# Bounds-checked gathers in a graph-attention loop: padding indices point past the table

## The chip, the cores and the metric

One core of a Trainium2 chip runs the whole program, one launch. The metric is the device time of that launch in microseconds, smaller is better. TensorE is called PE, VectorE DVE, ScalarE ACT, GpSimd POOL and SyncE SP, as in the profile.

## The reference, cut to what matters

A small graph network on 6250 nodes of width 256: attention over the edges, a mixture of experts, a second graph layer, and routed experts. The change lies in the first part. The edge list has 206,250 entries (200,000 drawn ones in both directions and a loop for each node), and each node attends over its own edges:

```
q = (h @ Wq + bq).reshape(n, HEADS, HEAD_DIM) * scaling
k = (h @ Wk + bk).reshape(n, HEADS, HEAD_DIM)
v = (h @ Wv + bv).reshape(n, HEADS, HEAD_DIM)
s = jnp.einsum('ehd,ehd->eh', q[row], k[col])
m = jax.ops.segment_max(s, row, num_segments=n)
p = jnp.exp(s - m[row])
denom = jax.ops.segment_sum(p, row, num_segments=n)
attn = p / denom[row]
out = jax.ops.segment_sum(attn[:, :, None] * v[col], row, num_segments=n)
return out.reshape(n, HIDDEN) @ Wo + bo
```

For every edge the key and value row of its other end is needed. The kernel keeps both in one table in DRAM, `kv_table`, 6400 rows of 520 float32 (2080 bytes), and gathers rows from it.

## The kernel before, in words

**Stages ahead of the loop.** The edges are sorted by row. `part_tables` (from L570) cuts each node's run of edges into parts of at most 128 edges, and ranks all parts by their number of quads (groups of four edges), the longest first; the ranks are laid out as 63 blocks (`NSORT`) of 128 parts, a part to a partition. Parts of size zero have the last ranks. `parts.sorted_size` holds the size of each ranked part, `parts.first_edge` where its edges begin. A block has as many quads as its first, largest part. `parts.line` says for each of the 480 steps of the loop (`QUADS`) which block and which offset in it comes next; a step past the last quad of the last block is given block 62 and the last offset, 124 (`offset` is capped at 31 quads, `block_of` at 62).

**`edge_lists` (from L855).** For each block b POOL gathers the block's queries (L895) and 128 edge ends a part (L899, 63 times each), and ACT turns these ends from int32 to int16 into `ends_at` (L907). Beside it DVE writes `edge_masks`: a large number where an entry lies beyond its part's size. The stage ends with a barrier of all engines (L887).

**`attend` (from L974)** is the loop of 480 steps. Step q of each engine:

- ACT copies four indices per partition out of `ends_at` into `at_index` (L1092), a ring of four.
- POOL waits for that and for the ring slot's last reader (`weighted_ready`), and issues four indirect gathers (L1034), each of 128 rows of `kv_table`, one to a partition, into `at_kv`. The gathers carry no bounds check.
- DVE waits for the four gathers, multiplies keys by the query (L1156), adds up with the mask (L1163), takes the running least (L1166) and the gap to it (L1169), weights the values by the exponentials that ACT makes (L1175), and adds the sums of step q-2 to the state (L1185).
- PE copies the query into PSUM (L1058) and adds the four weighted rows (L1067), ACT scales the old state (L1119), SP stores each state (L1047).

All 480 steps are executed, whatever `parts.line` says of them; masked entries get a weight of zero. Ahead of the loop DVE makes four small fills (L1195 to L1198), and SP then starts one large fill of `extra_states` (L1041). After the loop follow `join_and_route` and the other layers.

The rows that the loop names in the program's text:

```
for j in range(QUAD):
    nc.gpsimd.indirect_dma_start(
        kv[:, u, j, :], None, kv_dram,
        bass.IndirectOffsetOnAxis(ap=index[:, u, j:j + 1], axis=0)).then_inc(gathered[u], 16)
```

One later indirect DMA is bounds-checked already: the stores of the result in `routed_tiles` (L2655, 56 of them), whose unused rows point past the output. The scatter at L1354 is an indirect store without such a check.

Of the kernel before, what the change touches and what calls it, by code (L numbers as in the profile page):

```python
# [23 lines left out]
ALU = mybir.AluOpType  # L24
ACT = mybir.ActivationFunctionType
AX = mybir.AxisListType

P = 128
# [5 lines left out]
NB = 50  # L34
# [22 lines left out]
RING = 4  # L57
# [7 lines left out]
NSORT = 63  # L65
# [9 lines left out]
assert PARTS < (NSORT - 1) * P and NPART % SIXES == 0 and ET % (2 * TILES) == 0  # L75
assert QUADS * P * QUAD >= (P // QUAD) * P * QUAD + E + (QUAD - 1) * PARTS - P * QUAD + 1
assert QUADS % SLOTS == 0 and QUADS <= 512
assert RE % HOTS == 0 and HOTS % 2 == 0 and (RE // HOTS) % 2 == 1


# [20 lines left out]
def chained(engine, sem, start=0):  # L101

    count = [start]

    def link(instruction):
        count[0] += 1
        instruction.then_inc(sem, 1)
        engine.wait_ge(sem, count[0])

    return link  # L110
# [458 lines left out]
def part_tables(nc, st, rows, start, row_no, ident, ones, before, iota_free, iota_part, row_edges, parts, cleared):  # L569
# [3 lines left out]
    with ExitStack() as ctx:  # L573
# [71 lines left out]
        with nc.Block() as block:  # L645
# [55 lines left out]
            def _(dve):  # L701
                link = chained(dve, chain)
# [81 lines left out]
                for g in range(NPART // SIXES):  # L784
                    u, at = g % 2, slice(g * SIXES, (g + 1) * SIXES)
# [15 lines left out]
                link(nc.vector.tensor_scalar(parts.row[:], two_int[:], 8, None, ALU.arith_shift_right))  # L801
                link(nc.vector.tensor_scalar(size_int[:], two_int[:], 255, None, ALU.bitwise_and))
                link(nc.vector.tensor_copy(parts.sorted_size[:], size_int[:]))
                link(nc.vector.tensor_scalar(size_int[:], size_int[:], QUAD - 1, None, ALU.add))
                link(nc.vector.tensor_scalar(size_int[:], size_int[:], 2, None, ALU.arith_shift_right))
                link(nc.vector.tensor_copy(most[:], size_int[:]))
# [26 lines left out]
class Parts:  # L833
# [3 lines left out]
    def __init__(self, nc, ctx, dram):  # L837
        def sb(name, shape, dt=F32):
            return ctx.enter_context(nc.sbuf_tensor(f"part_{name}", shape, dt))

        self.size = sb("size", [P, NPART])
        self.low, self.high = sb("low", [P, NPART]), sb("high", [P, NPART])
        self.extra, self.own = sb("extra", [P, CPP]), sb("own", [P, CPP])
        self.linked, self.first_run = sb("linked", [P, CPP]), sb("first_run", [P, CPP])
        self.target = sb("target", [P, CPP], I32)
        self.carries = sb("carries", [P, P])
        self.first_edge, self.row = sb("first_edge", [P, NSORT], I32), sb("row", [P, NSORT], I32)
        self.sorted_size, self.ends = sb("sorted_size", [P, NSORT]), sb("ends", [P, NSORT])
        self.line = sb("line", [1, 2 * 512], I32)
        self.opening = sb("opening", [P, 512])  # L850
        self.state_at = sb("state_at", [P, NPART], I32)
        self.cut_dram = dram("part_cut_line", (CPP * P,))
        self.line_dram = dram("part_quad_line", (2, 512), I32)


def edge_lists(nc, st, parts, cols_dram, q_dram, q_all, ends_at, masks, iota_free, iota_part, degree):
# [3 lines left out]
    with ExitStack() as ctx:  # L860
# [3 lines left out]
        got = sb("got", [P, RING, P], I32)  # L864
# [12 lines left out]
        gathered = [st.sem(f"el_gathered{k}") for k in range(RING)]  # L877
        copied = st.sem("el_copied")
# [8 lines left out]
        with nc.Block() as block:  # L887
# [15 lines left out]
            @block.scalar  # L903
            def _(act):
                for b in range(NSORT):
                    act.wait_ge(gathered[b % RING], b // RING * 16 + 16)
                    nc.scalar.copy(ends_at[:, b, :], got[:, b % RING, :]).then_inc(copied, 1)  # L907

            @block.tensor
            def _(pe):  # L910
# [63 lines left out]
def attend(nc, st, parts, q_all, ends_at, masks, kv_dram, state_dram, ident, xrow_dram):  # L974
# [8 lines left out]
    with ExitStack() as ctx:  # L983
        def sb(name, shape, dt=F32):
            return ctx.enter_context(nc.sbuf_tensor(f"at_{name}", shape, dt))

        kv = sb("kv", [P, RING, QUAD, KVW])
        index = sb("index", [P, RING, QUAD], I32)
# [10 lines left out]
        gathered = [st.sem(f"at_gathered{k}") for k in range(RING)]  # L999
# [13 lines left out]
        added = st.sem("at_added")  # L1013
        stored = [st.sem(f"at_stored{k}") for k in range(SLOTS)]
        emptied = st.sem("at_emptied")
        prefilled = st.sem("at_prefilled")
        GROUPS = QUADS // SLOTS

# [4 lines left out]
        with nc.Block() as block:  # L1023
            @block.gpsimd
            def _(pool):
                with pool.Fori(0, QUADS // RING) as s:
                    for u in range(RING):
                        q = s * RING + u

                        pool.wait_ge(weighted_ready, q + 1)  # L1030
                        pool.wait_ge(index_ready, q + 1)
                        pool.sem_inc(may_fetch, 1)
                        for j in range(QUAD):
                            nc.gpsimd.indirect_dma_start(  # L1034
                                kv[:, u, j, :], None, kv_dram,
                                bass.IndirectOffsetOnAxis(ap=index[:, u, j:j + 1], axis=0)).then_inc(gathered[u], 16)

            @block.sync
            def _(sp):
# [110 lines left out]
            @block.vector  # L1150
            def _(dve):
                def front(q, s, u):
                    v = u % 2
                    dve.wait_ge(gathered[u % RING], (s * 2 + u // RING) * (16 * QUAD) + 16 * QUAD)
                    dve.wait_ge(query_ready, q + 1)
                    nc.vector.tensor_tensor(  # L1156
                        product[:, :, :, 0:HD], kv[:, u % RING, :, 0:D].rearrange("p j (h d) -> p j h d", h=HEADS),
                        query[:, v, 0:D].unsqueeze(1).rearrange("p a (h d) -> p a h d", h=HEADS).to_broadcast([P, QUAD, HEADS, HD]),
                        ALU.mult).then_inc(product_ready, 1)

                    dve.wait_ge(mask_ready, q + 1)
                    dve.wait_ge(product_ready, q + 1)
                    nc.vector.tensor_reduce(score[:, v, 0:QUAD, :].rearrange("p j h -> p (j h)"),  # L1163
                                            product[:].rearrange("p j h d -> p (j h) d"), AX.X, ALU.add).then_inc(reduced, 1)
                    dve.wait_ge(reduced, q + 1)
                    nc.vector.tensor_reduce(state[:, u % SLOTS, 0:HEADS], score[:, v, :, :].rearrange("p j h -> p h j"),  # L1166
                                            AX.X, ALU.min).then_inc(least_ready, 1)
                    dve.wait_ge(least_ready, q + 2)
                    nc.vector.tensor_tensor(gap[:, v, :, :], score[:, v, :, :],  # L1169
                                            state[:, u % SLOTS, 0:HEADS].unsqueeze(1).to_broadcast([P, QUAD + 1, HEADS]),  # L1170
                                            ALU.subtract).then_inc(gap_ready, 1)

                def back(q, u):
                    dve.wait_ge(power_ready, q + 1)
                    nc.vector.tensor_tensor(  # L1175
                        weighted[:, u % RING, :, :].rearrange("p j (h d) -> p j h d", h=HEADS),
                        kv[:, u % RING, :, KW:KVW].rearrange("p j (h d) -> p j h d", h=HEADS),
                        power[:, u % 2, 0:QUAD * HEADS].rearrange("p (j h) -> p j h", j=QUAD).unsqueeze(3).to_broadcast([P, QUAD, HEADS, HD + 1]),
                        ALU.mult).then_inc(weighted_ready, 1)

                def add(q, u):
                    dve.wait_ge(summed, q + 1)
                    dve.wait_ge(scaled, q + 1)
                    to = state[:, u % SLOTS, HEADS:SW]
                    nc.vector.tensor_tensor(to, to, sums[:, u % RING, 0:VW], ALU.add).then_inc(added, 1)  # L1185

                def step(q, s, u, first=False, last=False):
                    if not last:
                        front(q + 1, s + (u + 1) // SLOTS, (u + 1) % SLOTS)
                    back(q, u)  # L1190
                    if not first or q > 1:
                        add(q - 2, u - 2)

                dve.sem_inc(weighted_ready, RING)
                nc.vector.memset(state[:, SLOTS - 1, 0:HEADS], 0.0).then_inc(least_ready, 1)  # L1195
                nc.vector.memset(state[:, SLOTS - 1, HEADS:SW], 0.0).then_inc(added, 1)
                nc.vector.memset(empty[:, HEADS:SW], 0.0).then_inc(emptied, 1)
                nc.vector.memset(empty[:, 0:HEADS], BIG).then_inc(emptied, 1)  # L1198
                front(0, 0, 0)
                for u in range(SLOTS):  # L1200
                    step(u, 0, u, first=True)
                with dve.Fori(1, GROUPS - 1) as s:
                    for u in range(SLOTS):
                        step(s * SLOTS + u, s, u)
                for u in range(SLOTS):
                    step(QUADS - SLOTS + u, GROUPS - 1, u, last=u == SLOTS - 1)
                add(QUADS - 2, SLOTS - 2)
                add(QUADS - 1, SLOTS - 1)
# [1738 lines left out]
```

## Time and profile before

| what | value |
|---|---|
| median of 3 runs | 5721.67 us (5721.58 to 5724.18) |
| the profiled execution's own time | 5723.76 us |
| its span | 5721.6 us |
| busy: PE, DVE, ACT, POOL | 66%, 68%, 35%, 46% |
| mean granted PE clock | 0.796 |
| attention loop, first gather to last store of state | about 1021 to 3519 us |

The profile is of one execution. In its second part each row has 40 digits, one for each fortieth of the span (143 us); the loop fills digits 8 to 25. The rows of a line's own view give the shortest, median and longest duration in ns, what ended its engine's idle time, and the time from a DMA's issue to its landing. In the view by stretches a row holds a stretch, its length, the engine's busy time with the count of instructions, the granted PE clock, the busy share of the DMA engines and the GB/s that they moved.

### The profile page before, as it was taken

What the parts mean: (1) busy time and instruction counts of PE and PEld (TensorE: products, weight loads), DVE (VectorE), ACT (ScalarE), POOL (GpSimd) and SP (SyncE); (2) the same over time, 40 slices, a digit from 0 to 9 for tenths busy, and PEclk for the clock granted to TensorE, in tenths of its full rate; (3) what the DMA queues carried; (4) which work ended last, traced back from release to release, by engine and by line L of the source; (5) the groups of instructions that cost most, each with busy time, mean ns of one, the idle gap of its engine ahead of it and who ended that gap; (6) DMA issues with size and microseconds to landing.
All of it is one profiled execution on the core that took longest, in us unless ns stands there. A gap on an engine that the chain in (4) does not pass through costs nothing. (4 is left out here: it accounts for less than half of the span.)

```text
span 5721.6 us, 65773 instructions
## 1 busy us (share of the span) xinstructions
PE 3772.0 (66%) x15212; PEld 2665.9 (47%) x15213; DVE 3878.9 (68%) x5855; ACT 2014.0 (35%) x7614; POOL 2607.6 (46%) x2633
## 2 busy tenths in 40 slices
PE   5455075566666666666666664478986655797998
PEld 2232065344444444444444442365554655334887
DVE  6888787688888888888888765672222799703111
ACT  1111000455555555555555442333332010222332
POOL 0000358777777777777777655403442300001332
PEclk9777555688888888888888766679998577897999
DMA  3001211888888888888888997431112300400111
GB/s 103 34 34 54 92 31 52 251 242 241 241 242 240 242 241 240 242 241 241 242 240 241 200 179 175 139 128 46 55 53 74 122 0 0 143 14 23 49 53 32
DMA packets 362247, 788.16 MB, mean 138 GB/s; under 512 B 61955, under 2 KB 207536, under 8 KB 361517
## 3 DMA queue, kind: packets, MB, share of 16 engines
q0 software_dynamic: 187264, 597.05, 38.4%
q1 hardware_dynamic: 174900, 190.14, 9.7%
q8 instruction: 36, 0.59, 0.0%
q14 instruction: 47, 0.38, 0.0%
HBM read 641.84 MB, written 146.06 MB: 138 GB/s over the span
## 5 line engine op out<-in xcount | busy, mean ns | idle before, releaser
L1034 POOL DMA_INDIRECT at_kv<-kv_table,at_index x1920 | 1814.5, 945 | 667.1 <-issue 553.1
L1067 PE MATMUL at_sums<-at_weighted,ident 128*128 128x264 f32 x3840 | 1344.3, 510 | 872.0 <-DVE at_weighted L1175 872.0
L1067 PEld LDWEIGHTS at_sums<-at_weighted,ident 128*128 128x128 f32 x3840 | 900.9, 246 | 1285.6 <-DVE at_weighted L1175 1072.1
L1119 ACT ACTIVATE at_state<-at_state,at_fade 128x33 f32<-128x33 f32 x3840 | 870.6, 310 | 142.0 <-DVE at_state L1185 142.0
L1156 DVE TENSOR_TENSOR at_product<-at_kv,at_query 128x1024 f32<-128x1024 f32 x480 | 586.2, 1221 | 299.5 <-DMA at_kv<-kv_table,at_index 295.7
L1163 DVE TENSOR_REDUCE at_score<-at_product 128x32 f32<-128x1056 f32 x480 | 601.4, 1253 | 49.4
L1175 DVE TENSOR_TENSOR at_weighted<-at_kv,at_power 128x1056 f32<-128x1056 f32 x480 | 598.8, 1248 | 0.0
L1058 PE MATMUL at_query<-q_all,ident 128*128 x960 | 354.8, 458 | 88.4 <-PEq L887 76.6
L1110 ACT ACTIVATE at_power<-at_gap 128x32 f32<-128x32 f32 x480 | 96.5, 201 | 864.9 <-DVE at_gap L1169 864.9
L1058 PEld LDWEIGHTS at_query<-q_all,ident 128*128 128x128 f32 x960 | 236.3, 246 | 149.6 <-issue 89.3
L1727 POOL IOTA routed_slots_node<- 128x50 f32 x1 | 0.2, 173 | 666.3 <-ACTq L1724 666.3
L2311 PE MATMUL neighbours_table<-neighbours_heavy,neighbours_low 125*128 125x150 bf16 x1650 | 177.1, 295 | 143.1 <-DVE neighbours_heavy L2348 143.1
L2703 PE MATMUL rt_ph<-rt_xt,routed_w 128*128 128x256 f32 x896 | 230.7, 386 | 29.2 <-ACT xn L2727 28.3
L1944 PE MATMUL mx_ph<-mixture_w,mx_xt 128*128 x424 | 212.8, 625 | 54.0 <-ACT mx_xt L1862 53.8
L2311 PEld LDWEIGHTS neighbours_table<-neighbours_heavy,neighbours_low 125*128 125x128 bf16 x1650 | 171.7, 132 | 148.6 <-issue 148.6
L523 POOL IOTA row_no<- 128x50 f32 x1 | 0.2, 185 | 523.6 <-ACTq L520 523.6
L1837 POOL DMA_INDIRECT mixture_y<-mx_y,back_at x106 | 104.7, 987 | 283.1 <-DVE mx_y L1910 283.1
L417 DVE TENSOR_TENSOR so_keys<-so_keys 128x1024 f32<-128x1024 f32 x171 | 209.5, 1225 | 25.2 <-ACT so_keys L486 19.8
L1902 DVE TENSOR_TENSOR mx_raw<-mx_ph,mixture_b 128x512 f32<-128x512 f32 x106 | 73.3, 692 | 220.9 <-PE mx_ph L1944 220.9
L2693 PE MATMUL rt_py<-routed_wd,xn 128*128 x896 | 220.9, 379 | 0.0
L418 DVE TENSOR_TENSOR so_keys<-so_keys 128x1024 f32<-128x1024 f32 x171 | 208.5, 1219 | 0.0
L1185 DVE TENSOR_TENSOR at_state<-at_state,at_sums 128x264 f32<-128x264 f32 x480 | 202.8, 423 | 4.9 <-ACT at_state L1119 4.9
(574 smaller groups left out, 6324.8 us busy)
## 6 DMA issues: line engine op xcount, KB each, us to landing
part_states<-at_state SPq DMA_DIRECT2D x480, 136.0 KB, 3.5
at_kv<-kv_table,at_index POOLq DMA_INDIRECT x1920, 4.0
kv_table<-qkv_kv SPq DMA_DIRECT2D x50, 260.0 KB, 2.1
xn<-mixture_y SPq DMA_DIRECT2D x12, 896.0 KB, 8.5
mixture_w<-in_L_ffn_W SPq DMA_DIRECT2D x16, 512.0 KB, 8.7
routed_wd<-in_L_ffn_Wd SPq DMA_DIRECT2D x8, 1024.0 KB, 11.9
extra_states<-at_empty SPq DMA_DIRECT2D x1, 6800.0 KB, 35.6
jr_more<-extra_states SPq DMA_DIRECT2D x7, 952.0 KB, 6.9
```

The costliest lines, as they stand in the source:

```text
L417: nc.vector.tensor_tensor(to[:, :, 0, :], *pair, ALU.min).then_inc(exchanged, 1)
L1034: nc.gpsimd.indirect_dma_start(kv[:, u, j, :], None, kv_dram, bass.IndirectOffsetOnAxis(ap=index[:, u, j:j + 1], axis=0)).then_inc(gathere ...
L1058: nc.tensor.matmul(query[:, u % 2, 0:D], ident[:], q_all[:, bass.ds(block_no, 1), :].rearrange("p a d -> p (a d)"), start=True, stop=True) ...
L1067: last = nc.tensor.matmul(to, ident[:], weighted[:, u % RING, j, :], start=(j == 0), stop=(j == QUAD - 1))
L1119: last = nc.scalar.activation(state[:, u % SLOTS, at], state[:, (u - 1) % SLOTS, at], ACT.Copy, scale=fade[:, u % RING, h:h + 1])
L1156: nc.vector.tensor_tensor(product[:, :, :, 0:HD], kv[:, u % RING, :, 0:D].rearrange("p j (h d) -> p j h d", h=HEADS), query[:, v, 0:D].uns ...
L1163: nc.vector.tensor_reduce(score[:, v, 0:QUAD, :].rearrange("p j h -> p (j h)"), product[:].rearrange("p j h d -> p (j h) d"), AX.X, ALU.ad ...
L1175: nc.vector.tensor_tensor(weighted[:, u % RING, :, :].rearrange("p j (h d) -> p j h d", h=HEADS), kv[:, u % RING, :, KW:KVW].rearrange("p ...
L1944: last = nc.tensor.matmul(ph[:, k, :], xt[:, k, c * P:(c + 1) * P], w1_sb[:, bass.ds(e, 1), c, :].rearrange("p a h -> p (a h)"), start=(c ...
L2311: last = nc.tensor.matmul(table[:, 0:WIDE], low[:, u, t, :], heavy[:, u, t, :, :].rearrange("p v n -> p (v n)"), start=False, stop=False)
L2693: last = nc.tensor.matmul(py[:, u % 2, k, 0:D], hidden[:, hc, k * P:(k + 1) * P], wd_sb[:, bass.ds(experts[k], 1), hc, :].rearrange("p a d ...
L2703: last = nc.tensor.matmul(ph[:, hc % PH, 0:2 * P], w1_sb[:, c, hc * P:(hc + 1) * P], xt[:, u % 2, c, :], start=(c == 0), stop=(c == DC - 1))
```

## The change

Four edits, all for the one loop:

- `part_tables` writes `parts.past`, 6400 (`PAST`) for a part of size zero and 0 for every other.
- `edge_lists` adds it to the part's 128 edge ends, in the same ACT instruction that turned them to int16. Every index of a zero-size part is then at least 6400. Entries beyond the size of a part that has edges keep their indices.
- The gathers of `attend` get `bounds_check=6399, oob_is_err=False`: an entry above the bound moves nothing.
- As the rows of `at_kv` that nothing is moved to would hold whatever lay there, DVE fills the whole ring (128 x 8320 float32) with zeros, and POOL waits for that ahead of the loop.

```
+PAST = NB * P
...
                 link(nc.vector.tensor_copy(parts.sorted_size[:], size_int[:]))
+                link(nc.vector.tensor_scalar(parts.past[:], parts.sorted_size[:], 0.0, float(PAST), ALU.is_equal, ALU.mult))
...
+        self.past = sb("past", [P, NSORT])
...
-                    nc.scalar.copy(ends_at[:, b, :], got[:, b % RING, :]).then_inc(copied, 1)
+                    nc.scalar.activation(ends_at[:, b, :], got[:, b % RING, :], ACT.Identity, bias=parts.past[:, b:b + 1]).then_inc(copied, 1)
...
+        kv_filled = st.sem("at_kv_filled")
...
             @block.gpsimd
             def _(pool):
+                pool.wait_ge(kv_filled, 1)
                 with pool.Fori(0, QUADS // RING) as s:
...
-                                bass.IndirectOffsetOnAxis(ap=index[:, u, j:j + 1], axis=0)).then_inc(gathered[u], 16)
+                                bass.IndirectOffsetOnAxis(ap=index[:, u, j:j + 1], axis=0),
+                                bounds_check=NB * P - 1, oob_is_err=False).then_inc(gathered[u], 16)
...
+                nc.vector.memset(kv[:], 0.0).then_inc(kv_filled, 1)
                 dve.sem_inc(weighted_ready, RING)
```

In the built program one register move on POOL, of the bound 6399, stands ahead of each of the gathers, inside the loop; the other engines have the same instructions in the same order but for the two added on DVE and the changed kind on ACT.

## Rows read from the trace of the kernel before

**Rows 1.** The page: POOL's tenths by slice, and the gathers' group.

```profile
POOL 0000358777777777777777655403442300001332
...
L1034 POOL DMA_INDIRECT at_kv<-kv_table,at_index x1920 | 1814.5, 945 | 667.1 <-issue 553.1
```

**Rows 2.** Stretches of 100 us, instructions of L1034 alone.

```profile
3100.00:3200.00 100.00, 75.63 (x81) 0.83 0.84 240
3200.00:3300.00 100.00, 56.80 (x61) 0.64 0.95 178
3300.00:3400.00 100.00, 55.83 (x60) 0.65 0.95 178
3400.00:3500.00 100.00, 56.67 (x60) 0.69 0.98 180
```

**Rows 3.** L1034's own view, in 1021 to 3190 us, then in 3205 to 3480 us.

```profile
L1034 POOL DMA_INDIRECT at_kv<-kv_table,at_index x1733: 941/946/973, 1021.8 to 3189.3; - x193
  issue: 504.9, 1658
DMA to landing us min/median/max: 3.4/3.9/7.9
...
L1034 POOL DMA_INDIRECT at_kv<-kv_table,at_index x164: 940/946/955, 3204.3 to 3477.2; - x164
DMA to landing us min/median/max: 5.6/8.3/13.0
```

**Rows 4.** POOL in order of time: start, us, instruction, idle time before it.

```profile
1997.16 0.94 POOL L1034 DMA_INDIRECT at_kv<-kv_table,at_index  x1 [0.30 <-issue]
1998.41 0.95 POOL L1034 DMA_INDIRECT at_kv<-kv_table,at_index  x1 [0.31 <-issue]
1999.66 0.95 POOL L1034 DMA_INDIRECT at_kv<-kv_table,at_index  x1 [0.30 <-issue]
2000.91 0.95 POOL L1034 DMA_INDIRECT at_kv<-kv_table,at_index  x1 [0.30 <-issue]
```

**Rows 5.** DVE in order of time: the first operation of two neighbouring steps.

```profile
1997.03 1.22 DVE L1156 TENSOR_TENSOR at_product<-at_kv,at_query 128x1024 f32<-128x1024 f32 x1 [0.45 <-DMA at_kv<-kv_table,at_index]
...
2001.91 1.22 DVE L1156 TENSOR_TENSOR at_product<-at_kv,at_query 128x1024 f32<-128x1024 f32 x1 [0.31 <-DMA at_kv<-kv_table,at_index]
```

**Rows 6.** In order of time: the loop's last gather, and its last product.

```profile
3497.43 0.94 POOL L1034 DMA_INDIRECT at_kv<-kv_table,at_index  x1 [0.30 <-issue]
...
3506.63 1.22 DVE L1156 TENSOR_TENSOR at_product<-at_kv,at_query 128x1024 f32<-128x1024 f32 x1 [0.26 <-DMA at_kv<-kv_table,at_index]
```

**Rows 7.** Own views of an unchecked scatter (from 3604 us) and of the checked stores.

```profile
L1354 POOL DMA_INDIRECT extra_states<-jr_extra,part_target x15: 967/971/982, 3603.0 to 3620.9; - x15
...
L2655 POOLq MOVE  x56: 29/29/38, 5291.1 to 5711.3; - x56
L2655 POOL DMA_INDIRECT out<-rt_y,routed_back_at x56: 982/1003/1033, 5291.9 to 5712.8; - x56
```

**Rows 8.** POOL by stretches: two pairs of checked stores; then DMA queue, 5711 to 5721.6 us.

```profile
5680.00:5683.40 3.40, 1.97 (x2) 1.00 0.11 39
5711.00:5714.00 3.00, 1.97 (x2) 0.97 0.01 0
...
q0 software_dynamic: 96, 0.00, 0.6%
out<-rt_y,routed_back_at POOLq DMA_INDIRECT x2, 2.1
```

**Rows 9.** Groups by shape: two DVE fills; then the loop's start in order of time.

```profile
L393 DVE MEMSET raw_src<- 128x2048 int32 x1 | 1.8, 1765 | 0.8 <-PEq L2844 0.8
L191 DVE MEMSET x_first<- 128x512 f32 x1 | 0.5, 485 | 4.0 <-PEq L116 4.0
...
1020.37 0.07 DVE L1195 MEMSET at_state<- 128x8 f32 x1 [44.67 <-PEq L887]
1021.82 0.95 POOL L1034 DMA_INDIRECT at_kv<-kv_table,at_index  x1 [5.08 <-ACT at_index L1092]
```

**Rows 10.** Groups by shape: ACT's conversion of the edge ends.

```profile
L907 ACT CAST ends_at<-el_got 128x128 int16<-128x128 int32 x63 | 18.8, 299 | 438.7 <-DMA el_got<-edge_cols,part_first_edge 438.7
```

More of the change, by code:

```diff
@@ L77 @@
 assert QUADS % SLOTS == 0 and QUADS <= 512
+PAST = NB * P
 assert RE % HOTS == 0 and HOTS % 2 == 0 and (RE // HOTS) % 2 == 1
@@ L803, in _ @@
                 link(nc.vector.tensor_copy(parts.sorted_size[:], size_int[:]))
+                link(nc.vector.tensor_scalar(parts.past[:], parts.sorted_size[:], 0.0, float(PAST), ALU.is_equal, ALU.mult))
                 link(nc.vector.tensor_scalar(size_int[:], size_int[:], QUAD - 1, None, ALU.add))
@@ L847, in __init__ @@
         self.first_edge, self.row = sb("first_edge", [P, NSORT], I32), sb("row", [P, NSORT], I32)
+        self.past = sb("past", [P, NSORT])
         self.sorted_size, self.ends = sb("sorted_size", [P, NSORT]), sb("ends", [P, NSORT])
@@ L906, in _ @@
                     act.wait_ge(gathered[b % RING], b // RING * 16 + 16)
-                    nc.scalar.copy(ends_at[:, b, :], got[:, b % RING, :]).then_inc(copied, 1)
+                    nc.scalar.activation(ends_at[:, b, :], got[:, b % RING, :], ACT.Identity, bias=parts.past[:, b:b + 1]).then_inc(copied, 1)
             @block.tensor
@@ L1015, in attend @@
         emptied = st.sem("at_emptied")
+        kv_filled = st.sem("at_kv_filled")
         prefilled = st.sem("at_prefilled")
@@ L1025, in _ @@
             def _(pool):
+                pool.wait_ge(kv_filled, 1)
                 with pool.Fori(0, QUADS // RING) as s:
@@ L1035, in _ @@
                                 kv[:, u, j, :], None, kv_dram,
-                                bass.IndirectOffsetOnAxis(ap=index[:, u, j:j + 1], axis=0)).then_inc(gathered[u], 16)
+                                bass.IndirectOffsetOnAxis(ap=index[:, u, j:j + 1], axis=0),
+                                bounds_check=NB * P - 1, oob_is_err=False).then_inc(gathered[u], 16)
             @block.sync
@@ L1192, in step @@
                         add(q - 2, u - 2)
+                nc.vector.memset(kv[:], 0.0).then_inc(kv_filled, 1)
                 dve.sem_inc(weighted_ready, RING)
```

## The prediction

> **What bounds the loop now.** I read the page first, for where the time lies: the gathers of L1034 are the costliest group of POOL, and POOL's tenths stand at 7 through most of the loop and fall to 6 and 5 at its end [rows 1]. A busy share of 7 tenths hides what the order of time shows: each gather keeps POOL for 0.945 us, and the next one starts 0.30 us later, again and again [rows 4]. Any four neighbouring gathers include the place where one step of four ends and the next begins, with its waits and register work, and the distance there is no longer. So POOL issues without a pause, at 0.945 + 504.9/1658 = 1.250 us a gather, 5.00 us a step [rows 3]. DVE has less to do: its first operations of two steps stand 4.88 us apart, 0.31 us of it idle for the gather's data, so alone it would need 4.57 us [rows 5]. POOL's issue is the bound of the loop's first part, and the DMA engines, at a share of 0.84, are near but not at theirs.
>
> **The end of the loop is another matter.** Taken by stretches of 100 us, 81 gathers an interval become 60, the DMA share rises to 0.95 to 0.98 although the rate falls from 240 to 178 GB/s [rows 2], and the landing goes from 3.9 to 8.3 us [rows 3], while a gather's own time on POOL stays 946 ns. There the data, not POOL, is late. Counting gathers, number 1733 starts at 3189.3 us [rows 3], so step 434 (the first is 0) begins with number 1737, near 3194.3 us, and the slow part begins with it. I ran the kernel's rule for parts over the reference's own edges: 7807 parts have edges, the quads of all blocks add up to 434, and 480 - 434 = 46 steps are left, all with block 62 at offset 124, where every part has size zero. The place where the trace turns slow is the place where the useful steps end. Most of the parts there lie in the padding of the edge list, whose edge end is 0: the partitions read the same row of the table over and over, and I take that for why these reads are slow. Of the other 434 steps, only one has a zero-size part, and one alone. So the change leaves the traffic of 434 steps as it is, about 16,000 masked entries in them included, and takes away the whole gather traffic of 46.
>
> **The sum, part by part**, against the profiled execution of 5723.76 us.
>
> 1. *Tail.* Gathers 1737 to 1920 start from 3194.3 to 3497.43 us [rows 6]: 303.1 us for 183 distances, 1.656 us each. With nothing to move, POOL's own pace decides: 1.250 plus the price of the check. 183 x 1.264 = 231.3 us, so **-71.8 us**. DVE's 4.57 us a step and the stores of state go on under POOL's 5.06 us, as they do in the first part.
>
> 2. *Price of the check.* No checked gather is in the trace, but there are checked stores. Two of them that follow only their own kind, with their rows in range, took 1.97/2 = 0.985 us [rows 8], and unchecked scatters in a row 0.971 [rows 7]: 14 ns. I take 14, since the loop too is one kind of gather in a row. The bounds: nothing, if a gather's check is free, and 1003 - 971 = 32 ns between the medians, where the checked stores stand between other kinds [rows 7]. 1736 gathers ahead of the tail x 14 ns = **+24.3 us**, all of it on the path, because POOL is the bound and nothing covers it.
>
> 3. *The register move* ahead of each gather, 29 ns on POOL's queue [rows 7]. I cost it at nothing: the queue runs ahead of the engine, and the waits and register work at a step's end do not widen the 0.30 us either [rows 4]. If that cover fails, 1919 x 29 ns = 55.7 us comes back.
>
> 4. *Filling the ring.* DVE's fills grow by (1765 - 485)/1536 = 0.833 ns an element [rows 9]; 8320 elements take 485 + 7808 x 0.833 = 6.99 us. DVE starts at 1020.37, so POOL can start near 1027.6 instead of 1021.82 [rows 9]: **+5.8 us**. ACT's indices and PE's queries are made meanwhile. Behind this fill on DVE are its four small ones, and behind those SP's large fill of the extra states, which moves with POOL's start and gives no wait of its own. The bounds are 5 and 8 us.
>
> 5. *Drain.* From the last gather's start to the last product it is now 9.2 us [rows 6]. A pair of checked stores whose rows were all past the bound moved 0.00 MB and landed in 2.1 us [rows 8]; with 0.4 us for what follows, 2.5 remain: **-6.7 us**.
>
> 6. *The small edits.* ACT's conversion, 299 ns, waits for data 438.7 us in sum [rows 10]; a somewhat slower kind is hidden there but for the last of 63. The new DVE operation has 63 elements, between fills of 8 elements (0.07 us) and 512 (0.485 us) [rows 9]. Together under 0.5 us, left out.
>
> Sum: -71.8 + 24.3 + 5.8 - 6.7 = -48.4, so 5675.4 us for the profiled execution. The median of the runs is 2.1 us below its time, and the forecast is **5673 us**, 0.85% faster. With a check of 0 ns it is 5646, with 32 ns 5708. The gain is gone at 14 + 48.4/1.919 = 39 ns a gather. What is late next in the tail is POOL's issue.
>
> A row and a rule differ on the tail. The pair of stores with nothing to move kept POOL for 1.97 us, the pair with rows in range for 1.97 us too [rows 8]: an entry out of bounds saves POOL nothing. The Trainium skill ("DMA: Bandwidth & Descriptors", SWDGE vs HWDGE vs iDMA) says that a GpSimd core computes one descriptor pair per DMA operation and appends it to a ring; read so that a skipped entry needs no pair, POOL would get quicker in the tail, which is the second rival. The trace speaks against that reading.
>
> **The rivals.**
>
> - *The price per gather is larger, slower in the end.* Place: POOL's issue in all 480 steps, where every nanosecond counts 1919 times. The check costs the 32 ns of the medians and the move is not hidden, 61 ns together: 47 ns over my price, 5673 + 90 = 5763 us. It is slower than before from 39 ns on, and by more than 0.2% from 45 ns. For it: L2655's median of 1003 ns, and that no checked gather has been seen. Against: the equal distances of rows 4, and that first stores after another kind are longer anyway.
> - *Skipped entries save POOL time*, so that DVE sets the tail's pace: 46 x (5.06 - 4.57) = 22.5 us more, 5651 us. Against it stand the equal pairs [rows 8].
> - *The check costs under 7 ns*: 5646 to 5660 us. Scatter and gather need not agree.
> - *The change doesn't take the tail away*: the pace of the tail came not from the bytes, and skipped entries wait just as long. Terms 1 and 5 fall away, and the time is about 5752 us. Against it: 0.00 MB and 2.1 us of landing for skipped rows [rows 8].
>
> **How the numbers follow.** A measurement of this kernel can tell about 0.2%, 11 us, from no change. Chances: the forecast with a check of 7 to 28 ns (5660 to 5700) 0.58; the cheap check or the saving on POOL together 0.18; 28 to 45 ns 0.10, of which 0.03 are still faster by over 0.2%; the dear check with its move 0.10; the tail that stays 0.04. Faster: 0.58 + 0.18 + 0.03 = 0.79; same 0.07; slower 0.14. The range, 5640 to 5715 us, reaches from most of the cheap cases past the 32 ns bound, and leaves out the slower cases (0.14) and about 0.05 at the bottom.
>
> **What would show it.** In the profile after: gathers of about 959 ns (946 before) with 0.30 us between them, in range or not; 79 to 80 gathers per 100 us from the loop's start to its end, no slow part; in the last 46 steps a DMA rate of about 27 GB/s (the stores of state alone); the fill of the ring near 7.0 us and the first gather near 1027.6; the last gather near 3453. Wrong would be a distance of over 0.31 us between gathers, a gather above 980 ns, a tail still at 60 per 100 us, or POOL waiting for DVE there.

## The result and the profile after

The change made the kernel slower by 0.5%: median 5750.2 us of 5 runs (5740.4 to 5753.1), against 5721.9 before (5 runs), a ratio of 1.0047 with a 95% interval of 1.0035 to 1.0060. Measured again (e11 below), beside a before of 5712.4, it came to 5742.5, again 1.0047 [1.0030, 1.0064]. The forecast was 5673.

The page of the changed kernel, the group that answers to rows 1:

```profile
L1039 POOL DMA_INDIRECT at_kv<-kv_table,at_index x1920 | 1915.8, 998 | 601.5 <-issue 562.1
```

A gather now keeps POOL for 998 ns, 52 more. The same line's own view, up to 3190 us and then in the padded steps, where no row is moved:

```profile
L1039 POOLq MOVE  x1660: 29/29/38, 1028.4 to 3187.0; - x185
L1039 POOL DMA_INDIRECT at_kv<-kv_table,at_index x1657: 992/998/1031, 1029.2 to 3189.1; - x185
...
L1039 POOL DMA_INDIRECT at_kv<-kv_table,at_index x212: 994/998/1025, 3204.7 to 3479.6; - x106
DMA to landing us min/median/max: 2.1/2.1/4.3
```

The median is the same where rows are moved and where none is. And stretches of 100 us, to be held against rows 2:

```profile
3100.00:3200.00 100.00, 76.52 (x78) 0.81 0.81 232
3200.00:3300.00 100.00, 76.52 (x78) 0.79 0.77 221
...
3400.00:3500.00 100.00, 76.69 (x77) 0.81 0.11 27
```

The slow tail is gone: 77 gathers per 100 us up to the end, at 27 GB/s of stores alone. But ahead of the tail, where there were 81, there are now only 77 to 78 as well. In order of time, the fill, the first two gathers and the last one:

```profile
1021.07 6.99 DVE L1200 MEMSET at_kv<- 128x8320 f32 x1 [46.72 <-issue]
1029.19 1.03 POOL L1039 DMA_INDIRECT at_kv<-kv_table,at_index  x1 [13.79 <-issue]
1030.53 1.00 POOL L1039 DMA_INDIRECT at_kv<-kv_table,at_index  x1 [0.30 <-issue]
...
3531.70 1.00 POOL L1039 DMA_INDIRECT at_kv<-kv_table,at_index  x1 [0.30 <-issue]
```

The idle time between gathers is still 0.30 us, so the register move is hidden. The first gather starts 7.4 us later than before [rows 9], the last 34.3 us later [rows 6], and the next stage's first gather 27.7 us later (3522.7, now 3550.4). In the table a distance is the time from one gather's start to the next one's, and the drain is the time from the last gather to the next stage's first instruction:

| term | forecast, us | measured in the two profiles, us |
|---|---|---|
| first gather | +5.8 | +7.4 |
| 1736 gathers ahead of the tail | +24.3 | +91.7 (distance 1.2514, now 1.3042) |
| tail, 183 distances | -71.8 | -64.8 (303.13 to 238.38) |
| drain | -6.7 | -6.6 (24.6 to 18.0) |
| sum over the loop | -48.4 | +27.7 |

The loop's +27.7 accounts for the +28.3 of the medians. The profiled execution itself was only 16.7 us over the earlier one, because its next stage, up to the mixture's first gather, took 10.5 us less: 342.7 us instead of 353.2. That stage's code is the same; the granted PE clock over it was 0.71 against 0.68, and the time of PE's operations 183 us against 195. Over all 13 profiles, of kernels alike in it but for the checks of one, it took 341 to 353 us, so I count it as spread of the executions, not as part of the change.

### The profile page after: what moved, and what is told of

Read it like the earlier page. It is cut to its first block and busy times, and to the rows that moved or that the text cites. A ratio compares the mean times of both kernels' runs of the same rounds, so it can differ in the third digit from the quotient of the medians.

```text
span 5738.6 us, 67695 instructions
## 1 busy us (share of the span) xinstructions
PE 3735.7 (65%) x15212; PEld 2644.5 (46%) x15213; DVE 3889.2 (68%) x5857; ACT 2019.3 (35%) x7614; POOL 2710.1 (47%) x2633
## 5 line engine op out<-in xcount | busy, mean ns | idle before, releaser
L1039 POOL DMA_INDIRECT at_kv<-kv_table,at_index x1920 | 1915.8, 998 | 601.5 <-issue 562.1
L1073 PE MATMUL at_sums<-at_weighted,ident 128*128 128x264 f32 x3840 | 1329.2, 505 | 923.8 <-DVE at_weighted L1181 923.6
L1064 PE MATMUL at_query<-q_all,ident 128*128 x960 | 334.5, 435 | 97.2 <-PEq L890 77.0
L1064 PEld LDWEIGHTS at_query<-q_all,ident 128*128 128x128 f32 x960 | 224.6, 234 | 152.7 <-issue 98.1
```

The source lines that it names most:

```text
L1039: nc.gpsimd.indirect_dma_start(kv[:, u, j, :], None, kv_dram, bass.IndirectOffsetOnAxis(ap=index[:, u, j:j + 1], axis=0), bounds_check=NB ...
L1064: nc.tensor.matmul(query[:, u % 2, 0:D], ident[:], q_all[:, bass.ds(block_no, 1), :].rearrange("p a d -> p (a d)"), start=True, stop=True) ...
L1073: last = nc.tensor.matmul(to, ident[:], weighted[:, u % RING, j, :], start=(j == 0), stop=(j == QUAD - 1))
```

## The experiments

My theory after the result: the check costs POOL about 52 ns in every gather wherever it stands, and the padded steps were slow because nearly all partitions read one row. The rivals were the register move, the fill or the skipped entries as causes of the price, and the bytes of the tail as the cause of its slowness. The kernel before had medians of 5712 to 5737 us on the chips used, so each ratio is to the runs of the kernel before on the same chip. e1 to e4 ran on one chip (before: 5737.2), e5 to e8 on a second (5728.6), e9 to e11 on a third (5712.4). The one profile of the kernel before is that of the first pair of runs, and I do not know their chip.

**e1_spread.** The tail without any check; the cut is against the changed kernel.

```
-link(...tensor_scalar(parts.past[:], parts.sorted_size[:], 0.0, float(PAST), ALU.is_equal, ALU.mult))
+link(...tensor_scalar(parts.past[:], parts.sorted_size[:], 0.0, iota_part[:, 0:1], ALU.is_equal, ALU.mult))
-    bounds_check=NB * P - 1, oob_is_err=False
-    pool.wait_ge(kv_filled, 1)
-    nc.vector.memset(kv[:], 0.0).then_inc(kv_filled, 1)
```

> The kernel before, but 0 to 127 (the partition's number) is added to the edge ends of zero-size parts, so that in the last 46 steps each partition reads a row of its own instead of nearly all reading row 0. No check, no fill. Theory (the tail is slow because the partitions read one and the same row): gathers stay at 946 ns, 80 to 81 per 100 us up to the last one, landing near 3.9 us in the tail, DMA rate there near 240 GB/s; 183 x (1.656 - 1.250) = 74 us less in the tail and 5 in the drain, so 5640 to 5650 us. Rival (the tail is slow for another reason, as its bytes or the stores of state): the tail stays at 60 gathers per 100 us and the time at 5722.

Measured: 5643.5 us against 5737.2, ratio 0.9838 [0.9825, 0.9852]. Stretches of its gather line, and the landing in the tail:

```profile
3200.00:3300.00 100.00, 75.66 (x80) 0.82 0.84 241
3300.00:3400.00 100.00, 75.65 (x80) 0.81 0.84 241
...
DMA to landing us min/median/max: 3.5/3.9/4.5
```

The same bytes are moved in the same number of steps, only from 128 rows instead of nearly all from one, and the tail runs at POOL's pace. In the profile, first gather to next stage took 2422.6 us instead of 2500.9 in the profile of the kernel before: 78 us less, as worked out. The medians differ by 94 us, and most of the remaining 15 us is this chip's own slow tail: e3 has the unchanged loop on the same chip. These are its gather number 1737, with which the padded steps begin, and its last one:

```profile
3207.66 0.95 POOL L1034 DMA_INDIRECT at_kv<-kv_table,at_index  x1 [0.30 <-issue]
...
3523.30 0.95 POOL L1034 DMA_INDIRECT at_kv<-kv_table,at_index  x1 [0.30 <-issue]
```

That is 315.6 us, where the first profile had 303.1: 12.5 us more. The one-row tail of e9, on the third chip, takes 296.4 us. The medians of the kernel before go the same way (5712 beside e9, 5722 with 303.1, 5737 beside e3), while the versions without a slow tail and without a check (e1, e7, e10) lie at 5641.8 to 5643.8 on the three chips. So I take it that the tail of one row is what differs from chip to chip. This version beats both kernels.

**e2_check_only.** `bounds_check=NB * P - 1, oob_is_err=False` put on L1034 of the kernel before, nothing else.

> The kernel before with the bounds check on the loop's gathers alone: no index is moved past the table, nothing is filled. Theory (the check itself costs POOL 52 ns a gather, in range or not): gathers near 998 ns, 0.30 us between them, 1736 x 52 ns = +90 us ahead of the tail, while the tail stays bound by its data at 1.656 us a gather and swallows the price there; 5800 to 5815 us. Rival (the longer gathers come from something else in the change, as the fill or the skipped entries): gathers stay at 946 ns and the time at 5722.

Measured: 5829.0 us, ratio 1.0161 [1.0146, 1.0177]. Its gather line:

```profile
L1034 POOL DMA_INDIRECT at_kv<-kv_table,at_index x1920 | 1915.8, 998 | 672.2 <-issue 555.1 <-ACT at_index L1093 93.7 <-DVE at_weighted L1176 23.4
```

998 ns without a fill and without one skipped entry: the price is the check's. The time is 14 us over the upper end of what I expected, but my range was counted from a before of 5722. Against the before of its own chip it is 91.8 us, where I expected 90. From its first to its last gather 2581.4 us pass, and its tail takes 317.1 of them. The unchecked tail of e3, on the same chip, takes 315.6: so the tail did swallow the price, all but 1.5 us of it.

**e3_check_others.** A check that is never exceeded, on ten lines of other indirect DMAs, the loop's left alone, as

```
-    bass.IndirectOffsetOnAxis(ap=share_at[:, i:i + 1], axis=0)).then_inc(
+    bass.IndirectOffsetOnAxis(ap=share_at[:, i:i + 1], axis=0), bounds_check=share_dram.shape[0] - 1, oob_is_err=False).then_inc(
```

> The kernel before with a bounds check, never exceeded, on all its other indirect gathers and scatters, the loop's gathers left alone. It measures the price by kind and size of row. Theory (a gather's check costs 52 ns whatever its row and stage, a scatter's 14): gathers of 4, 512, 1024, 1088 and 2048 bytes a row go from 946 to about 998 ns, scatters from 971 to 985. Rival (the price hangs on the bytes of a row, or on the load of the loop): short rows show 10 to 20 ns, only the loop's show 52. The whole kernel stays within 10 us of before, as POOL is the bound in none of these stages.

(L2655 had a check already; the scatter of L2105 and the one gather of L2114 were left without, so it was not quite all of them.) Own views of its lines. The first is the loop's, without a check; the others have rows of 2048, 1088 and, for the scatter L1354, 1088 bytes, and of 4 bytes:

```profile
L1034 POOL DMA_INDIRECT at_kv<-kv_table,at_index x1920: 942/949/976, 1030.1 to 3523.3; - x192
...
L529 POOL DMA_INDIRECT rs_got<-edge_rows,rs_leaf_int x50: 993/1002/1248, 584.9 to 673.2; - x50
L1349 POOL DMA_INDIRECT jr_extra<-part_states,part_state_at x16: 995/1002/1012, 3550.2 to 3569.8; - x16
L1354 POOL DMA_INDIRECT extra_states<-jr_extra,part_target x16: 985/987/13203, 3617.7 to 3649.3; - x16
...
L2647 POOL DMA_INDIRECT rt_factor<-routed_shares,rt_share_at x56: 996/1000/1009, 5301.9 to 5682.3; - x56
```

Before, these medians were 946 (the loop), 944, 946, 971 and 944 ns. In this execution the unchecked gathers of the loop are 3 ns longer too, and so are the gathers of e4, e5 and e8, checked or not; that much belongs to the execution. The checked gathers are 56 to 58 ns longer, 53 to 55 of them the check's, with 4 bytes a row or 2048, outside the loop as inside it (52 in e2 and in the changed kernel). A checked scatter after scatters is 16 longer, some 13 of them the check's. So both halves of the theory hold and the rival does not: the bytes of a row and the load of the loop don't matter, the direction does. That is shown for DMAs that follow their own kind. Where gathers and scatters alternate (L1831 and L1837), the medians go from 970 to 1029 and from 987 to 1019 ns, so a scatter pays about 30 there; and the medians of L895 and L899 (1.8 us, single ones up to 2.6) are spread too widely to tell.

The one run took 5749.5 us, 12.3 more than before on its chip, where I expected less than 10. The loop's first gather starts at 1030.1 us, in e1 and e2 at 1022.6 and 1021.5. The stage ahead has 126 gathers that are now checked, and 126 x 53 ns would be 6.7 us; that POOL bounds that stage is thus likely, and not shown.

**e4_register_once.** The changed kernel with the bound in a register set ahead of the loop.

```
+    past = pool.alloc_register("at_past")
+    pool.reg_mov(past, NB * P - 1)
-    bounds_check=NB * P - 1, oob_is_err=False
+    bounds_check=past, oob_is_err=False
```

> The changed kernel with the bound put in a register once ahead of the loop, so that no register move stands before the gathers. Theory (the price is in the gather's own 998 ns and the move is hidden in the 0.30 us): nothing changes, within 3 us of the changed kernel, distance 1.30 us. Rival (the move delays the gather or is counted in it): the distance falls by up to 29 ns, 1919 x 29 ns = 56 us less.

```profile
L1041 POOL DMA_INDIRECT at_kv<-kv_table,at_index x1920 | 1921.2, 1001 | 600.4 <-issue 562.0 <-DVE at_weighted L1183 22.8 <-ACT at_index L1100 15.5
```

Gathers of 1001 ns, and (3537.8 - 1030.5)/1919 = 1.307 us from one to the next, against 1.304 with the moves; the 3 ns are those of the execution (its unchecked gathers of `jr_extra` are at 949 instead of 946). The move costs nothing. The median was 5751.5, against 5750.2 for the changed kernel in the first pair. The ratio, 1.0026 [1.0016, 1.0035], is below the 1.0047 of the changed kernel, which fits the before of this chip: by e3 its one-row tail is 12.5 us longer (shown under e1), and the changed kernel has no such tail.

**e5_no_fill.** The changed kernel without the fill and its wait.

> The changed kernel without the fill of the ring and the wait for it (the first four steps' rows are all real ones here, so every slot is written before a row is skipped). Theory (the fill is 7 us and delays the first gather by 7.4): the first gather starts near 1022 us, the loop is otherwise as in the changed kernel (998 ns, 1.302 us), 7 us less. Rival (the fill costs nothing in the end, or has an effect on the gathers): no difference, or a gather of 946 ns.

5743.5 us, ratio 1.0023 [1.0014, 1.0033]. From DVE's first fill to the first gather 1.55 us pass (1022.49 to 1024.04) instead of 8.12 (1021.07 to 1029.19): the fill holds the first gather back 6.6 us. Gathers of 1001 ns, in an execution whose unchecked ones are at 949: the fill has no part in their price.

**e6_check_tail.** As e5, but checked gathers only in steps 432 to 479.

```
+    with pool.Fori(0, 432 // RING) as s:
+        for u in range(RING):
+            gathers(s * RING + u, u)
+    with pool.Fori(432 // RING, QUADS // RING) as s:
+        for u in range(RING):
+            gathers(s * RING + u, u, bounds_check=NB * P - 1, oob_is_err=False)
```

> The changed kernel without the fill, with the check only on the gathers of steps 432 to 479; the first 432 steps have unchecked gathers. Its split is right for these inputs alone. Theory (the price is paid where the check stands): 1728 gathers at 946 ns, 192 at 998 ns, tail at 1.302 us instead of 1.656: 183 x 0.354 = 65 us less there, 7 in the drain, so about 72 us under before, some 15 us over the spread version or less. Rival (any checked gather in the loop slows all of them): 998 ns everywhere and a time like the changed kernel's.

5654.9 us, ratio 0.9872 [0.9855, 0.9888]: 73.7 us under before, 72 expected. Its gather line, up to 3185 us (the first 432 steps) and in the tail:

```profile
L1034 POOL DMA_INDIRECT at_kv<-kv_table,at_index x1728: 942/946/962, 1023.1 to 3184.7; - x192
...
L1034 POOL DMA_INDIRECT at_kv<-kv_table,at_index x181: 994/998/1008, 3200.3 to 3434.7; - x181
```

The price is paid where the check stands, 52 ns, and nowhere else. This is the change's idea almost without its price, for inputs whose last useful step is known.

**e7_eight_rows, e10_two_rows, e9_row_40.** As e1, with the partition's number divided by 16, by 64, and with a constant 40 for all, added instead.

```
+    link(nc.vector.tensor_scalar(parts.few_int[:], parts.few_int[:], 4, None, ALU.arith_shift_right))
```

> The spread version, but with the partition's number divided by 16 added, so that the padded entries of the last 46 steps read rows 0 to 7 only, 16 partitions each. Theory (many reads of one row at a time are slow): between the two, landing 4 to 8 us, 61 to 80 gathers per 100 us in the tail, time 5643 to 5735 us. If the slow reads come only where all read one row, eight rows are as good as 128: 80 per 100 us. If the rows must be spread wide, it stays at 60.

> The spread version, but with the partition's number divided by 64 added: the padded entries read rows 0 and 1, 64 partitions each. With eight rows nothing was slow. If a row's reads are served one by one, two rows take half as long as one, and since the tail before was slowed from 1.250 to 1.656 us a gather, half of that is under POOL's 1.250 us: 80 per 100 us. If slowness sets in with any wide sharing: between 60 and 80.

> The spread version, but with 40 added for every partition, so that the padded entries nearly all read row 40. Theory (many reads of one row are slow, whichever row it is): the tail is as slow as before, 60 gathers per 100 us, landing near 8 us, time near that of before. Rival (row 0 is slow for its own sake, for instance by its place in memory): a tail of 80 per 100 us.

The stretch from 3300 to 3400 us with eight rows, with two, with one, each from its own kernel:

```profile
3300.00:3400.00 100.00, 75.64 (x81) 0.83 0.73 240
```

```profile
3300.00:3400.00 100.00, 75.05 (x81) 0.81 0.79 239
```

```profile
3300.00:3400.00 100.00, 55.87 (x60) 0.70 0.90 183
```

Landing in the tail is 3.9, 4.7 and 7.3 us. Row 40 is as slow as row 0, so it is not row 0's own doing; two rows are already enough to hide the slowness behind POOL. The times, one each, were 5641.8, 5643.8 and 5709.6 us, the last close to before on its chip (5712.4); the first two ran on different chips.

**e8_fewer_steps.** e1 with `QUADS = 440`.

> The spread version with 440 steps instead of 480. It leaves out the guarantee that the steps are enough for any edge list (434 are needed for this one). It measures what the padded steps cost even when their data is cheap: 40 steps x 5.00 us = 200 us less than the spread version, about 5443 us. Rival (the steps are hidden behind other work): less than 100 us.

One run, 5449.9 us, 194 us under e1 (which ran on another chip): 4.84 us a step, near the 5.00 of POOL's pace. Of the 303 us of the slow tail, 229 (183 x 1.250) are POOL's pace, and only the other 74 came from the data.

**e11_changed_again.**

> The changed kernel once more, unaltered, on the chip of the two runs beside it, for a second profile. By the first one the loop (first gather to the first gather of the next stage) is 25 us longer than before net, and the next stage was 10 us shorter in the one profiled execution. If that 10 us is chance of one execution, the stage's length differs here; the gathers stay at 998 to 1002 ns and the time is 5740 to 5760 us.

Gathers from 1029.2 to 3531.8 us, as in the first profile to a tenth; the next stage 346.1 us instead of 342.7.

## Why the prediction was wrong

- *What bounds the loop, and the tail*: right. POOL's issue was the bound, step 434 the border, the 46 steps slow from reads of one row (e9, e10), and they went to POOL's pace.
- *Term 2, the price of the check*: this step failed. I took 14 ns, and gave 32 as its upper bound, from stores, the only checked rows in the trace. For stores it was good: e3 shows 13 to 16 for scatters in a row. Gathers pay 52 to 55. The distance between them grew by 52.8 ns (1.2514 to 1.3042 us), not 14; the error of 38.8 ns counts 1919 times, 74 us: 5673 + 74 = 5747, against 5750 measured. I had written that scatter and gather need not agree, and used it only for a cheaper check, although nothing in the trace bounded a gather's from above.
- *Term 3, the register move*: right, hidden (the equal idle times, and e4).
- *Term 4, the fill*: 6.99 us as worked out; DVE began it 0.7 us later (1021.07), and POOL starts 1.1 us after its end, not 0.2, so +7.4. Taken out again in e5, it gave back 6.6.
- *Terms 1 and 5*: -64.8 instead of -71.8, for the price in term 2 alone; -6.6 instead of -6.7.
- *The small edits*: ACT's conversion went from 299 to 402 ns and stayed hidden.
- *The point of decision* was the one that mattered: 39 ns a gather, and the measured 52 lies past it. The slower rival named the right place and the right side, but its price was put together from 32 ns and an exposed move, and the move took no part. A gather above 980 ns was among the signs of being wrong that I had named.
- *The descriptor rule* (the Trainium skill, "DMA: Bandwidth & Descriptors", SWDGE vs HWDGE vs iDMA): by the reading that a skipped entry needs no descriptor pair, the tail's gathers would be shorter. They are not: 998 ns with rows and without. The queue's packets fit that: a skipped gather still makes all of them. In the tail of the changed kernel, 3300 to 3500 us, 154 gathers have 12,320 of them, 80 each, with 0.09 MB in all; in the tail before, 3210 to 3480 us, 160 gathers have 12,840, also 80 each, with 42.75 MB.

## What to carry to other kernels

Where gathers are issued back to back and POOL is the bound, a bounds check is paid in each of them, 52 to 55 ns here, so it must earn that over all gathers and not only over those that skip: 71 us saved on 184 gathers did not pay for 92 on 1736. Give padding entries different rows to read before thinking of skipping them; that cost one small DVE operation and a somewhat longer conversion on ACT, and won 1.6% (e1; with two rows, on the chip with the shortest tail, 1.2%). And price an operation from a row of its own kind; if there is none, its upper bound stays open and has to widen the range.

## What the runs showed that I had not expected

- After their own kind, indirect gathers with a check had medians of 998 to 1002 ns whatever their rows (4 to 2080 bytes), unchecked ones 944 to 949; scatters 987 against 971 to 974. Without a check the gather is the quicker one, with it the slower.
- A gather whose 128 entries are all out of range keeps POOL for as long as one that moves 266 KB (998 ns), and lands in 2.1 us.
- Nearly all of 128 partitions reading one 2080-byte row held the DMA engines at a share of 0.95 to 0.98 for 178 to 180 GB/s (0.88 to 0.90 for 180 to 183 in e9). With two rows it was 0.79 for 239, with eight 0.73 for 240; ahead of the tail, with rows all over the table, the same two executions show 0.83 for 241 and 0.84 for 242. So for the same rate one row cost the DMA engines more than many, and two or eight cost them less.
- That one-row tail took 296, 303 and 316 us in the profiles of three unchecked versions (e9, before, e3), where e9 and e3 ran on different chips. At POOL's pace the same gathers took 229 to 230 us on all three chips (e1, e7, e10).
